# A state-space, long-convolution and mixture feed-forward kernel on one core: the start-up's order changed, the router's small tensors moved to PSUM, one large exponential cut in two

## The chip, the cores and the metric

The kernel runs on one core of one Trainium2 chip. The metric is the device time of one execution in microseconds (us), shorter being better. The five engines of the core work in parallel and meet through semaphores: TensorE (PE, matrix products), VectorE (DVE), ScalarE (ACT), GpSimd (POOL) and SyncE (SP, which issues the DMA transfers here). Each runs its own instructions strictly in the order in which they were written.

## The reference, cut to what matters

```
h = s4d_kernel(x)                    # 64 batch entries, 128 heads: [64, 128, 1024], from complex exponentials of dt*A
h = concat([cls, h], axis=1)         # one more row ahead: [64, 129, 1024]
K = s4_kernel(...)                   # one kernel of length 1024: sums over 64 roots, then an inverse FFT
h = h + causal_convolution(layernorm(h), K) + D * layernorm(h)
x = layernorm(h)
base   = x @ W_base.T + b_base                       # 1024 x 1024
gate   = sparsemax(x @ W_router.T + b_router)        # 8 experts
expert = ((x @ lora_A) * gate) @ lora_B              # 8 experts of rank 16
h = h + base + expert
```

All of it is float32.

## The kernel before, in words

The output has 64 x 129 rows of 1024. They are worked in 65 tiles: tile 0 holds the class row, which is the same for all 64 batch entries, and tiles 1 to 64 hold two heads each (2 x 64 = 128 rows). Every TensorE product that has to be exact is made of three: each operand is split into a high part (rounded to the fast float format) and a low part (what is left), and the helper `three` issues high x high, high x low, low x high. ScalarE writes the high parts and VectorE or GpSimd the low parts.

`step(t, par, turn)` is written once for each engine, and `steps` calls it for t = 0, 1, 2, then in a hardware loop (`Fori`, two steps in one pass), then for the last ones. "Step n" below means TensorE's step n. In step n TensorE does, in this order: the convolution of tile n as a block triangle (`triangle`, two banks of `p_a`) with sums of blocks (`t_sum`) and a correction `u`; the first of three parts of the feed-forward of tile n-1 (`feed_forward(.., 0)`), which also holds the low-rank and router columns; the two heads of the next tile (`p_b <- g, q`, semaphore `h1T`); the second and third part of the feed-forward. Inside the third part, after two of its eight blocks, it turns `hw`, the low-rank result times the gate (line L628), and waits before that for `gated` and for `h1lo`. Last come three small products with `lora_b` (`lb_hi`, `lb_lo`), which wait for `hw_split`.

VectorE's step: statistics of tile n (it waits for `h1_sb`), `centre`, `residual` (which needs `rs1` from GpSimd), statistics again, then `gate_step` (eight instructions on 8 to 128 columns, each of which waits for the one before), one `finish`, `low_h1` (the low part of the next tile's rows, semaphore `h1lo`), `phases` (eight more small instructions that end in `angles`), `hw_lo`, `products`, and three `finish`. ScalarE's step: the turned rows `h1_sb` (line L764), `high_g`, `x_to_psum`, `u_y`, the cut of `h2` (L783), `take_h1` and `high_h1`, `high_u`, `part_h1` (which sets off a DMA that turns the rows), `hw_hi`, `waves` (a sine of the angles), `h2_t` and `h2_hi`, `high_q`. GpSimd's step: `rs1`, `low_g` (`g_split`), `make_q`, `h2_bias` (L965), `rs2`, `make_u`, `low_u`, `make_powers`, `make_g`, `low_h2`.

Ahead of the steps stands the start-up. VectorE and GpSimd work out exponentials and the planes of the state-space kernel (`exp_poly`, `em1`, `planes_t`); TensorE sums over the 64 roots (L515, L516: 32 products that wait for `s4_v` and release `s4_sum`); VectorE turns these into the 1024 values of the kernel, which go out to memory and come back spread over the partitions (`t_rev`, semaphore `k_back`); TensorE reverses them (L532, `t_rev`), makes their running sum (`sum_of_kernel`, L465, `cum_mm`) and sums of their blocks (L536, `t_sum_s`). Between all this the eight row blocks of `W_base` are centred (`centre_w`: ScalarE 0 to 5, GpSimd 6 and 7), turned on TensorE (`turn_w`) and split (`high_w`, `low_w`).

`size` holds an exponential for every head. The first 16 heads (tiles 1 to 8) are made at the start. The room of the other 112 is used for loads until step 1; their arguments are made by VectorE in step 2 (L1270) and their exponential by ScalarE in step 2 (L804).

## Time and profile before

| what | value |
|---|---|
| median of three runs | 1474.72 us (1474.14 to 1478.35) |
| the profiled execution | 1477.94 us, of which its span is 1476.2 us |
| busy in the span: PE, DVE, ACT, POOL | 1433.8, 1194.3, 984.9, 1084.1 us |
| mean granted TensorE clock | 0.987 of full |

The span runs from the first to the last instruction of the profiled execution. In the timelines below each row is the start, the duration, the engine, the line, the operation, the tile that is written and those that are read, their forms and the number of instructions merged into the row; what stands in brackets is how long the engine was idle before it and what released it. A row of windows is a stretch, its length, the busy time of PE, PEld, DVE, ACT and POOL in it with their instructions, the granted TensorE clock as a share of full (0.5 is 1.2 GHz, 1 is 2.4 GHz), the DMA share and GB/s. `top_sums`, `tau`, `logit` are the router's small tensors, `h` stands for `h1` and `h2`, `early` for weight blocks 4 to 7, and `size` also for the loads that lie in its room.

### The profile page before, as it was taken

What the parts mean: (1) busy time and instruction counts of PE and PEld (TensorE: products, weight loads), DVE (VectorE), ACT (ScalarE), POOL (GpSimd) and SP (SyncE); (2) the same over time, 40 slices, a digit from 0 to 9 for tenths busy, and PEclk for the clock granted to TensorE, in tenths of its full rate; (3) what the DMA queues carried; (4) which work ended last, traced back from release to release, by engine and by line L of the source; (5) the groups of instructions that cost most, each with busy time, mean ns of one, the idle gap of its engine ahead of it and who ended that gap; (6) DMA issues with size and microseconds to landing.
All of it is one profiled execution on the core that took longest, in us unless ns stands there. A gap on an engine that the chain in (4) does not pass through costs nothing.

```text
span 1476.2 us, 26116 instructions
## 1 busy us (share of the span) xinstructions
PE 1433.8 (97%) x8487; PEld 1383.3 (94%) x8487; DVE 1194.3 (81%) x2417; ACT 984.9 (67%) x961; POOL 1084.1 (73%) x1279
## 2 busy tenths in 40 slices
PE   4888999999999999999999999999999999999998
PEld 3688999999999999999999999999999999999997
DVE  8877888888888888888888888888888888888853
ACT  8567666766766676676667667666766766676661
POOL 6775787777778777777877777787777778777851
PEclk7899999999999999999999999999999999999999
DMA  5133333333333333333333333333333333333341
GB/s 220 34 59 74 80 77 80 75 78 78 89 78 78 78 75 78 78 89 78 78 78 75 77 78 89 78 78 78 76 76 78 89 78 78 78 77 76 73 85 43
DMA packets 288981, 117.90 MB, mean 80 GB/s; under 512 B 269945, under 2 KB 278658, under 8 KB 288962
## 3 DMA queue, kind: packets, MB, share of 16 engines
q1 hardware_dynamic: 288962, 117.67, 33.0%
q8 instruction: 10, 0.16, 0.1%
q14 instruction: 9, 0.07, 0.0%
HBM read 16.71 MB, written 33.82 MB: 34 GB/s over the span
## 4 chain that ended last, share of the span: by engine, by line
PE 91%; DVE 6%; ACT 1%; issue 1%; DMA 0%; DVEq 0%; ACTq 0%
PE p_f L457 20%; PE p_f L458 20%; PE p_f L459 20%; PE p_a L457 7%; PE p_a L458 6%; PE p_a L459 6%; PE p_b L457 3%; PE p_b L459 3%; PE p_b L458 3%; PE p_a L474 2%; PE p_b L628 1%; DVE st L1157 1%; DVE h_halves L335 1%; ACT h L764 1%; DVE wa_lo L1128 0%
## 5 line engine op out<-in xcount | busy, mean ns | idle before, releaser
L457 PE MATMUL p_f<-wa_hi,h_hi 128*128 128x386 f32 (+1 forms) x1560 | 537.6, 345 | 2.3 <-issue 2.1
L458 PE MATMUL p_f<-wa_lo,h_hi 128*128 128x386 f32 (+1 forms) x1560 | 531.2, 341 | 0.0
L459 PE MATMUL p_f<-wa_hi,h_lo 128*128 128x386 f32 (+1 forms) x1560 | 530.4, 340 | 0.0
L1157 DVE BATCH_NORM_STATS2 st<-h 128x6 f32<-128x512 f32 x260 | 167.3, 685 | 183.2 <-ACT h L764 176.6
L457 PEld LDWEIGHTS p_f<-wa_hi,h_hi 128*128 128x128 f32 x1560 | 297.1, 190 | 6.1 <-issue 2.8
L458 PEld LDWEIGHTS p_f<-wa_lo,h_hi 128*128 128x128 f32 x1560 | 295.8, 190 | 3.0
L459 PEld LDWEIGHTS p_f<-wa_hi,h_lo 128*128 128x128 f32 x1560 | 294.6, 189 | 0.0
L783 ACT ACTIVATE h_t<-h 128x2048 uint16<-128x2048 uint16 x64 | 122.4, 1913 | 174.9 <-DVE h L1218 174.9
L913 POOL TENSOR_TENSOR g_a<-g_a,g_b 128x1024 f32<-128x1024 f32 x64 | 154.0, 2406 | 42.1 <-DVE g_b L1172 42.1
L887 POOL TENSOR_TENSOR power<-wave,size 128x128 f32<-128x128 f32 x64 | 29.6, 462 | 198.7 <-ACT wave L661 198.5
L932 POOL TENSOR_TENSOR h_lo<-h_t,h_hi 128x1024 fp32r<-128x1024 f32 x65 | 156.2, 2403 | 13.9 <-ACT h_hi L814 13.9
L811 ACT ACTIVATE h_t<-h_turned 128x2048 uint16<-128x2048 uint16 x64 | 162.9, 2545 | 0.3 <-DMA h_turned<-h_t 0.3
L764 ACT ACTIVATE h<-h_turned 128x2048 uint16<-128x2048 uint16 x64 | 162.8, 2543 | 0.0
L965 POOL TENSOR_TENSOR h_bias<-h,biases 128x1024 f32<-128x1024 f32 x65 | 156.3, 2405 | 6.8 <-DVE h L1218 6.8
L925 POOL TENSOR_TENSOR g_lo<-g_a,g_hi 128x1024 fp32r<-128x1024 f32 x64 | 153.6, 2401 | 1.6 <-ACT g_hi L717 1.6
L1180 DVE TENSOR_TENSOR top_sums<-biases,top 128x64 f32<-128x64 f32 x65 | 142.2, 2188 | 2.2
L457 PE MATMUL p_a<-t_hi,h_hi 128*128 128x512 f32 (+2 forms) x390 | 138.6, 355 | 3.8 <-DVE t_first L1295 2.1
L458 PE MATMUL p_a<-t_lo,h_hi 128*128 128x512 f32 (+2 forms) x390 | 132.4, 340 | 0.0
L459 PE MATMUL p_a<-t_hi,h_lo 128*128 128x512 f32 (+2 forms) x390 | 132.2, 339 | 0.0
L731 ACT ACTIVATE h_halves<-h_t 128x2048 uint16<-128x2048 uint16 x64 | 121.3, 1896 | 0.0
L1194 DVE SCALAR_TENSOR_TENSOR res<-p_f,rstd,h_bias 128x250 f32<-128x250 f32 (+2 forms) x195 | 105.0, 567 | 0.5
L1212 DVE SCALAR_TENSOR_TENSOR p_a<-neg_cum,mv,p_a 128x512 f32<-128x512 f32 x130 | 93.0, 753 | 13.1 <-PE p_b L459 5.0
(221 smaller groups left out, 3148.3 us busy)
## 6 DMA issues: line engine op xcount, KB each, us to landing
out<-res SPq DMA_DIRECT2D x129, 256.0 KB, 3.0
x_in<-in_x SPq DMA_DIRECT2D x64, 128.0 KB, 2.1
early<-in_w_base SPq DMA_DIRECT2D x4, 512.0 KB, 9.6
h_bias<-in_w_base SPq DMA_DIRECT2D x2, 512.0 KB, 6.2
res<-in_w_base SPq DMA_DIRECT2D x2, 512.0 KB, 8.1
h_turned<-h_halves SPq DMA_TRANSPOSE x64, 3.7
h_turned<-h_t SPq DMA_TRANSPOSE x64, 3.7
biases<-in_biases SPq DMA_DIRECT2D x1, 552.0 KB, 11.7
```

The costliest lines, as they stand in the source:

```text
L457: pe.matmul(o, x_hi, y_hi, start=start, stop=False)
L458: pe.matmul(o, x_hi, y_lo, start=False, stop=False)
L459: return pe.matmul(o, x_lo, y_hi, start=False, stop=stop)
L764: act.activation(halves_of(h1[:, :]), h1_turned[:, :, :].rearrange("p (r k) c -> p r (k c)", r=2), ACT.Copy)\
L783: act.activation(h2_halves.rearrange("p (r l) -> p r l", r=2), halves_of(h2[:, :]), ACT.Copy).then_inc(S["h2cut"], 1)
L811: act.activation(halves_of(flat_t(h2_t)), h2_turned[:, :, :].rearrange("p (r k) c -> p r (k c)", r=2), ACT.Copy)\
L913: pool.tensor_tensor(flat(g_a), flat(g_a), flat(g_b), ALU.add).then_inc(S["g_done"], 1)
L925: pool.tensor_tensor(flat(g_lo), flat(g_a), flat(g_hi).bitcast(F32), ALU.subtract).then_inc(S["g_split"], 1)
L932: pool.tensor_tensor(h2_lo[:, par, :, :], h2_t[:, :, :], h2_hi[:, par, :, :].bitcast(F32), ALU.subtract)\
L965: pool.tensor_tensor(h2_bias[:, par, :], h2[:, :], bias, ALU.add).then_inc(S["h2b"], 1)
L1157: ins = dve.bn_stats(st[:, s, half, :], src[:, 512 * half:512 * half + 512])
L1180: then(dve.tensor_tensor(top_sums[:, :, :], sparse[:, 0:E * E].rearrange("p (k i) -> p k i", k=E), bcast(top[:, :], 1, E), mul))
```

## The change

It leaves the arithmetic as it is and moves or recuts work:

1. The roots are summed in 16 products of 64 rows by 128 columns where there were 32 of 64 by 64, with one wait between the two groups of eight. The table `k_half` is laid out to fit.
2. In the start-up TensorE reverses the kernel ahead of the running sum and makes the sums of blocks inside step 0; ScalarE's and VectorE's queues follow that order, VectorE makes `products(1)` ahead of `phases(2)`, and the polynomial behind `em1` is cut in two and moved behind the kernel's values.
3. ScalarE centres weight blocks 6 and 7 too. GpSimd's and ScalarE's step 0 and step 1 are ordered anew, and so is `turn_w(5)`.
4. The exponentials of the other 112 heads are made in two halves: VectorE in steps 2 and 3, ScalarE in steps 3 and 4 and ahead of the cut of `h2`. Steps 3 and 4 are therefore written out, and the hardware loop begins at step 5.
5. `logit`, `top` and `tau` of `gate_step` lie in PSUM, in unused columns of the bank that also holds the router's columns.

```diff
-            for t in range(3):
+            for t in range(5):
                 step(t, t % 2, (t - 1) // 2)
-            with eng.Fori(1, TILES // 2 - 2) as i:
+            with eng.Fori(2, TILES // 2 - 2) as i:
...
             for q in range(NB):
-                for half in range(2):
-                    rows = slice(half * N, half * N + N)
-                    o = p_s[rows, NB * q:NB * q + NB].rearrange("p (j r) -> p j r", r=2)
-                    pe.matmul(o, inv_re[rows, q::NB], z[rows, :, 1:3], start=True, stop=False)
-                    last = pe.matmul(o, inv_im[rows, q::NB], z[rows, :, 0:2], start=False, stop=True)
+                half, nth = divmod(q, NB // 2)
+                rows = slice(half * N, half * N + N)
+                o = p_s[:, NB * q:NB * q + NB].rearrange("p (j r) -> p j r", r=2)
+                if q == NB // 2:
+                    last.then_inc(S["s4_half"], 1)
+                    pe.wait_ge(S["s4_half"], 1)
+                pe.matmul(o, inv_re[rows, nth::NB // 2], z[rows, :, 1:3], start=True, stop=False)
+                last = pe.matmul(o, inv_im[rows, nth::NB // 2], z[rows, :, 0:2], start=False, stop=True)
...
@@ ScalarE, end of the start-up
+            act.wait_ge(S["t_rev"], 1)
+            act.activation(t_hi[:, 0:6 * P], p_f[:, 0:6 * P], ACT.Copy).then_inc(S["t_hi_s"], 1)
             waves(1)
+            centre_w(6)
+            centre_w(7)
...
@@ ScalarE, step
-                if n == 1:
-                    high_g(2)
...
-                if nxt and (n is None or n >= 2):
+                if nxt and feed:
                     high_g(t + 1)
+                if n == 1:
+                    waves(3)
...
+                if n in (3, 4):
+                    act.wait_ge(S["size_rest"], n - 2)
+                    act.activation(rest[n - 3], rest[n - 3], ACT.Exp).then_inc(S["rest_done"], 1)
...
-                if n == 2:
-                    act.wait_ge(S["size_rest"], 2)
-                    act.activation(spare, spare, ACT.Exp).then_inc(S["rest_done"], 1)
...
@@ GpSimd, step
+                if n == 0:
+                    make_powers(2, 0)
                 if more:
                     make_q(t + 2, par)
...
                 if n == 0:
                     low_h2(0, 0)
+                    pool.wait_ge(S["ar_hi_s"], 1)
+                    pool.tensor_tensor(wa_lo[:, :, 0:AR], ar_raw, wa_hi[:, :, 0:AR].bitcast(F32), ALU.subtract).then_inc(S["ar_done"], 1)
                     make_g(2)
+                    make_rstd2(0, 0)
+                    low_q(2)
+                    low_g(2)
...
@@ VectorE, gate_step and step
-                then(dve.scalar_tensor_tensor(out=logit[:, :], in0=p_f[:, ER:AR], scalar=rstd2[:, prv, :], in1=b_router,
+                logit, top, tau = (p_f[:, 400 + i * E:400 + (i + 1) * E] for i in range(3))
+                then(dve.scalar_tensor_tensor(out=logit, in0=p_f[:, ER:AR], scalar=rstd2[:, prv, :], in1=b_router,
                                               op0=mul, op1=add))
-                then(dve.max(top[:, :], logit[:, :]))
+                then(dve.max(top, logit))
...
-                if n == 2:
-                    for at in (FIRST_HEADS, (FIRST_HEADS + H) // 2):
-                        hs = slice(at, at + (H - FIRST_HEADS) // 2)
-                        dve.tensor_tensor(size[:, hs, :], bcast(alpha[:, hs], 2, PW), bcast(powers[:, 0:PW], 1, (H - FIRST_HEADS) // 2),
-                                          mul).then_inc(S["size_rest"], 1)
+                if n in (2, 3):
+                    hs = slice(FIRST_HEADS + (n - 2) * REST, FIRST_HEADS + (n - 1) * REST)
+                    dve.tensor_tensor(size[:, hs, :], bcast(alpha[:, hs], 2, PW), bcast(powers[:, 0:PW], 1, REST),
+                                      mul).then_inc(S["size_rest"], 1)
```

GpSimd from the end of its step 0 into its step 1. Before (behind the `ISA` row stand `q_lo` and `g_lo` of tile 2, then `rs1` of tile 1):

```order
L932 TENSOR_TENSOR h_lo<-h_t,h_hi 128x1024 [waits w_tr,h2hi]
L913 TENSOR_TENSOR g_a<-g_a,g_b 128x1024 [waits g_prod]
L887 TENSOR_TENSOR power<-wave,size 128x128 [waits waves]
L891 TENSOR_TENSOR uw_prod<-power,planes_t 128x32 [waits g_step]
L891 TENSOR_TENSOR uw_prod<-power,planes_t 128x32
L894 TENSOR_TENSOR uw<-uw_prod 128x32 [waits g_step]
L319 ISA
L920 TENSOR_TENSOR q_lo<-q_a,q_hi 128x256 [waits h1T,q_hi_s]
L925 TENSOR_TENSOR g_lo<-g_a,g_hi 128x1024 [waits g_hi_s]
L948 TENSOR_TENSOR v_eps<-mv,eps 128x1 [waits h2_s,mvar1]
L950 TENSOR_TENSOR rstd<-v_eps,minus_half 128x1 [waits g_step]
```

Now (`v_eps` and `rstd` ahead of `q_lo` are `rs2` of tile 0, those behind the `ISA` row are `rs1` of tile 1):

```order
L912 TENSOR_TENSOR g_a<-g_a,g_b 128x1024 [waits g_prod]
L937 TENSOR_TENSOR v_eps<-mv,eps 128x1 [waits mvar2]
L939 TENSOR_TENSOR rstd<-v_eps,minus_half 128x1 [waits g_step]
L919 TENSOR_TENSOR q_lo<-q_a,q_hi 128x256 [waits h1T,q_hi_s]
L924 TENSOR_TENSOR g_lo<-g_a,g_hi 128x1024 [waits g_hi_s]
L886 TENSOR_TENSOR power<-wave,size 128x128 [waits waves]
L890 TENSOR_TENSOR uw_prod<-power,planes_t 128x32 [waits g_step]
L890 TENSOR_TENSOR uw_prod<-power,planes_t 128x32
L893 TENSOR_TENSOR uw<-uw_prod 128x32 [waits g_step]
L321 ISA
L952 TENSOR_TENSOR v_eps<-mv,eps 128x1 [waits h2_s,mvar1]
L954 TENSOR_TENSOR rstd<-v_eps,minus_half 128x1 [waits g_step]
```

The powers of tile 3 have moved behind `q_lo` and `g_lo` of tile 2, and `rs1` of tile 1 still stands behind both; `rs2` of tile 0 comes later than it did.

VectorE's `gate_step`, in every step. Before:

```order
L1177 SCALAR_TENSOR_TENSOR logit<-p_f,rstd,biases 128x8 [waits rs2,ar_mm]
L1179 MAX top<-logit 128x8 [waits v_step]
L1180 TENSOR_TENSOR top_sums<-biases,top 128x64 [waits v_step]
L1182 TENSOR_REDUCE tau<-top_sums 128x8 [waits v_step]
L1183 TENSOR_TENSOR tau<-tau,biases 128x8 [waits v_step]
L1184 TENSOR_REDUCE tau<-tau 128x1 [waits v_step]
L1185 TENSOR_SCALAR gate<-logit,tau 128x8 [waits v_step]
L1186 TENSOR_TENSOR hw<-p_f,gate 128x128 [waits v_step]
```

Now, in step 2, with the two rows behind `finish`:

```order
L1182 SCALAR_TENSOR_TENSOR p_f<-p_f,rstd,biases 128x8 [waits rs2,ar_mm]
L1184 MAX p_f<-p_f 128x8 [waits v_step]
L1185 TENSOR_TENSOR top_sums<-biases,p_f 128x64 [waits v_step]
L1187 TENSOR_REDUCE p_f<-top_sums 128x8 [waits v_step]
L1188 TENSOR_TENSOR p_f<-p_f,biases 128x8 [waits v_step]
L1189 TENSOR_REDUCE tau<-p_f 128x1 [waits v_step]
L1190 TENSOR_SCALAR gate<-p_f,tau 128x8 [waits v_step]
L1191 TENSOR_TENSOR hw<-p_f,gate 128x128 [waits v_step]
L1199 SCALAR_TENSOR_TENSOR res<-p_f,rstd,h_bias 128x250
L1210 TENSOR_TENSOR h_lo<-p_b,h_hi 128x2x8x64 [waits h1hi]
L1281 TENSOR_TENSOR size<-planes_t,powers 128x1792
```

None of the eight reads two tensors of SBUF of more than one column any more, and one half of the sizes follows where two did.

ScalarE around the exponential. Before, in step 2:

```order
L801 ACTIVATE hw_hi<-p_b 128x128 [waits o_mm,hwT]
L804 ACT_TABLE_LOAD
L804 ACTIVATE size<-size 128x3584 [waits size_rest]
L661 ACT_TABLE_LOAD [waits power_done]
L661 ACTIVATE wave<-angle 128x128 [waits angles]
```

Now, in step 3 (step 4 reads the same):

```order
L780 ACTIVATE u_y<-p_b 128x256 [waits u_added,y_mm]
L783 ACT_TABLE_LOAD
L783 ACTIVATE size<-size 128x1792 [waits size_rest]
L787 ACTIVATE h_t<-h 128x2048 [waits h2lo,h2_s]
L730 ACTIVATE h_t<-p_b 128x2x8x64 [waits h1T]
L725 ACTIVATE h_hi<-h_t 128x1024 [waits h1_t]
L669 ACTIVATE t_hi<-q_b 128x256 [waits u_done]
L734 ACTIVATE h_halves<-h_t 128x2048
L808 ACTIVATE hw_hi<-p_b 128x128 [waits o_mm,hwT]
L664 ACT_TABLE_LOAD [waits power_done]
L664 ACTIVATE wave<-angle 128x128 [waits angles]
```

The exponential has moved from behind `hw_hi` to behind `u_y`, a step later, and there are four loads of a function table where there were two.

## Rows read from the trace of the kernel before

**Rows 1.** The page, its first line.

```profile
span 1476.2 us, 26116 instructions
```

**Rows 2.** Windows from one step's start to the next: steps 2, 3 and 4.

```profile
93.12:119.06 25.94, 22.77 (x130) 21.62 (x130) 22.43 (x40) 18.44 (x16) 15.22 (x15) 0.96 0.32 58
119.06:143.35 24.29, 22.84 (x129) 21.33 (x129) 18.02 (x38) 17.21 (x18) 17.79 (x24) 0.97 0.34 71
143.35:164.80 21.45, 21.45 (x130) 20.89 (x129) 17.76 (x37) 14.85 (x15) 16.69 (x20) 1.00 0.39 80
```

**Rows 3.** What PE waited for over the whole span: total, times, longest.

```profile
PE p_b L628 <- DVE h_lo L1199: 3.5, 3, 1.8
PE p_f L457 <- DVE hw_lo L1276: 2.4, 1, 2.4
PE p_b L457 <- POOL g_lo L925: 2.1, 1, 2.1
```

**Rows 4.** Timeline of DVE in step 2.

```profile
104.99 2.40 DVE L1180 TENSOR_TENSOR top_sums<-biases,top 128x64 f32<-128x64 f32 x1
...
108.09 0.73 DVE L1185 TENSOR_SCALAR gate<-logit,tau 128x8 f32<-128x8 f32 x1
...
109.44 1.22 DVE L1199 TENSOR_TENSOR h_lo<-p_b,h_hi 128x1024 fp32r<-128x1024 f32 x1
110.57 3.95 DVE L1270 TENSOR_TENSOR size<-planes_t,powers 128x1792 f32<-128x1792 f32 x2
114.44 0.22 DVE L1142 TENSOR_TENSOR turn_f<-planes_t,powers 128x64 f32<-128x64 f32 x1
...
116.34 0.28 DVE L1276 TENSOR_TENSOR hw_lo<-p_b,hw_hi 128x128 fp32r<-128x128 f32 x1
```

**Rows 5.** Timeline of POOL beside the first of these.

```profile
104.90 2.41 POOL L965 TENSOR_TENSOR h_bias<-h,biases 128x1024 f32<-128x1024 f32 x1
```

**Rows 6.** Single lines of DVE, all instances: ns min/median/max, first and last start.

```profile
L1180 DVE TENSOR_TENSOR top_sums<-biases,top x65: 224/2401/2503, 84.3 to 1461.8; 128x64 f32<-128x64 f32 x65
L1185 DVE TENSOR_SCALAR gate<-logit,tau x65: 230/733/748, 85.6 to 1462.7; 128x8 f32<-128x8 f32 x65
L1172 DVE TENSOR_TENSOR g_a<-p_x,uw x64: 1212/1215/1219, 47.3 to 1407.7; 128x1024 f32<-128x1024 f32 x64
```

**Rows 7.** Timeline of ACT in steps 2 and 3, and in step 5.

```profile
105.92 1.06 ACT L722 ACTIVATE h_hi<-h_t 128x1024 fp32r<-128x1024 f32 x1
...
114.56 3.20 ACT L804 ACTIVATE size<-size 128x3584 f32<-128x3584 f32 x1 [1.84 <-DVE size L1270]
117.78 1.28 ACT L661 ACT_TABLE_LOAD   x1
...
173.63 1.91 ACT L783 ACTIVATE h_t<-h 128x2048 uint16<-128x2048 uint16 x1 [2.52 <-DVE h L1218]
...
183.12 0.31 ACT L661 ACTIVATE wave<-angle 128x128 f32<-128x128 f32 x1 [0.91 <-DVE angle L1152]
```

**Rows 8.** Windows at two places where the granted clock fell.

```profile
79.00:83.20 4.20, 4.20 (x16) 4.08 (x15) 4.06 (x8) 0.79 (x1) 3.53 (x7) 0.59 0.03 9
...
117.00:119.00 2.00, 2.00 (x9) 2.00 (x8) 2.00 (x3) 1.98 (x2) 0.00 (x0) 0.53 0.00 0
```

**Rows 9.** Timeline of the start-up, all engines, 34 to 48 us.

```profile
34.64 3.17 ACT L735 ACTIVATE h_turned<-h_t 128x128 f32<-128x128 f32 x8
...
37.87 3.78 PE L465 MATMUL p_b<-h_turned,ones 128*128 128x512 f32 x4
...
47.49 0.47 PE L457 MATMUL p_a<-t_hi,h_hi 128*128 128x512 f32 x1 [2.12 <-DVE t_first L1295]
```

**Rows 10.** Timeline of PE and ACT in step 1.

```profile
74.76 2.50 ACT L764 ACTIVATE h<-h_turned 128x2048 uint16<-128x2048 uint16 x1
...
78.10 0.47 PE L457 MATMUL p_b<-g_hi,q_hi 128*128 128x512 f32 x1 [2.06 <-POOL g_lo L925]
...
88.37 0.30 PE L628 MATMUL p_b<-ident,hw 128*128 128x128 f32 x1 [1.76 <-DVE h_lo L1199]
```

More of the change, by code:

```diff
@@ L1122, in _ @@
             dve.tensor_copy(k_rows, p_s[0:NB, 128:256]).then_inc(S["s4_ktc"], 1)
+            exp_poly(r, p, range(4, 8))
+            exp_scale(k, two)
+            tt(p, two, p, mul)
+            stt(em1, two, -1.0, p, add, add)
+            dve.sem_inc(S["em1_done"], 1)
             def low_w(i):
@@ L1244, in step @@
                         low_h1(1, p_b)
+                        low_w(5)
+                        centre_low_rank()
+                        products(2, 0)
                     if feed:
@@ L1259, in step @@
                 if n == 0:
-                    low_w(5)
-                    products(2, 0)
                     low_w(6)
@@ L1286, in _ @@
             low_w(1)
+            low_w(2)
             dve.wait_ge(S["turns"], 1)
             phases(1)
-            low_w(2)
             low_w(3)
-            own.start()
-            phases(2)
             dve.wait_ge(S["t_hi_s"], 1)
@@ L1296, in _ @@
             products(1, 1)
+            own.start()
+            phases(2)
             dve.wait_ge(S["t_sum_hi_s"], 1)
```

125 lines of the change are left out of this document (55 added, 70 removed).

## The prediction

> **What bounds the kernel now.** I read the windows from one step's start to the next first. Step 4 takes 21.45 us, and TensorE is busy for all of it at full clock; steps 2 and 3 take 25.94 and 24.29 us [rows 2]. I went on through the rows of TensorE and found none with a wait from step 4 to the start of step 64, so 60 steps are bound by TensorE's own products, and none of their number or size is changed. An edit can give time only ahead of 143.35 us, where step 4 begins, or behind the last loop. The waits of TensorE over the whole span say where: for the turn of `hw` (3.5 us in three waits), once for `hw_lo` (2.4 us) and once for `g_lo` (2.1 us) [rows 3]. All of them lie in steps 1 to 3. To them comes what the clock costs: behind such waits it was granted at half (0.53 and 0.59 in the windows shown) [rows 8].
>
> **Steps 2 and 3, the main term.** In step 2 VectorE makes both halves of the sizes (3.95 us) between `h_lo` and `phases`, so that `hw_lo` starts at 116.34 us [rows 4] and TensorE waits 2.4 us for it [rows 3]. ScalarE's exponential of 3584 columns (3.20 us, start at 114.56) and the table load behind it (1.28 us) [rows 7] make the next tile's rows late, and step 3 starts late on VectorE. Together the two steps are 4.49 + 2.84 = 7.3 us over step 4's 21.45 [rows 2]. What takes its place:
>
> - The gate. `top_sums` takes 2.40 us in step 2 [rows 4]. It reads two tensors in SBUF and is over (107.39) when GpSimd's `h_bias` is (107.31) [rows 5]; where nothing runs beside it, it takes 0.224 us [rows 6]. The last but one of the chain takes 0.73 us where it can take 0.23 [rows 4, 6]. The product `g_a<-p_x,uw`, which reads one operand in PSUM and one in SBUF and runs beside everything, stays within 1212 to 1219 ns [rows 6]. That is the form that `top_sums` gets. I take the free durations, so the chain is 2.2 + 0.5 = 2.7 us shorter; the bounds are nothing and 2.7.
> - The Trainium skill, SBUF — State Buffer, section "Who interferes with whom", says that a VectorE instruction with two SBUF inputs is blocked for the whole of a GpSimd instruction that reads SBUF, and one with at most one such input, outside the two-port modes, is not. By that rule the gate would be free of it, and the sum below would be the same as by the rows.
> - One half of the sizes now costs 3.95 / 2 = 1.98 us of VectorE in each of the steps 2 and 3, which is less than the 2.7 us that the gate gives back. In step 2 `h_lo` can then start when ScalarE's `h_hi` is over, at 106.98 [rows 7], and no longer at 109.44 [rows 4]. It ends about 108.2, the half at 110.1, `phases` (1.90 us from 114.44 to 116.34) [rows 4] at 112.0, and `hw_lo` at 112.3. TensorE wants `hw_lo` 20.2 us into its step (116.68 less its 2.4 and 0.8 us of wait in that step, less 93.12), at 113.3: 1.0 us of cover. The turn of `hw` is wanted at 110.0 and has `h_lo` at 108.2: 1.8 us of cover.
> - On ScalarE each half is a table load (1.28), an exponential of half the columns (1.6 to 1.7, from 3.20) and later a second table load (1.28) [rows 7]. The first two, 2.9 us, stand between `u_y` and the cut of `h2`, where ScalarE idled for 2.52 us in step 5 [rows 7]; 0.4 us stand out, and behind the cut it waits for TensorE's `h1T` anyway. The load ahead of `wave` falls into an idle time of 0.91 us [rows 7], and 0.4 us stand out there. I cost both at nothing; uncovered they would be 0.8 us a step.
>
> So I take steps 2 and 3 at 21.45 us each: 7.3 us less. The bounds are 5.2 (the gate isn't freed, below) and 7.3.
>
> **The start-up and steps 0 and 1.** I followed the new order through with the durations of the trace.
>
> - The roots: 32 products ran at half the array each. The 16 are of twice the width; by the rows of other small products they take between half the old time and the same. VectorE now comes to them earlier, since half of a polynomial has moved away, and the kernel's values are out about 2 us sooner. But ScalarE's eight blocks of the running sum start at 34.64 [rows 9] because ScalarE has been busy until then, so that doesn't reach `cum_mm`. `em1` is about 2 us later, and GpSimd's planes with it.
> - The reversal no longer stands behind the running sum's 3.78 us. Step 0's first product, at 47.49 before and behind a wait of 2.1 us for `t_first` [rows 9], starts near 44: the turn of block 3 ends at 38.3, the reversal at 40.2, the running sum at 43.9.
> - Most of it is given back. The sums of blocks now stand inside step 0, and ScalarE makes `high_w(5)` and `h2_t` ahead of what step 1's first product waits for. I get 61.3 for that product, 1.2 us sooner than before.
> - ScalarE now makes `g_hi` of tile 2 behind the turned rows `h` (74.76, 2.50 us) [rows 10] and not ahead. These come 1.5 us sooner, at 73.3, so `g_hi` is over at 76.8 and GpSimd's `g_lo` at 79.2. TensorE's product, at 78.10 before, starts at 79.2: 1.1 us later. GpSimd makes `rs1` of tile 1 behind `g_lo` and the powers, near 81.3, which is as late as before within 0.4 us.
> - The turn of `hw` in step 1, at 88.37 [rows 10], is bound by ScalarE's `take_h1` and `high_h1` behind `h2`. I get 88.1. The work between has 1.1 us less room, but there were 1.8 us of wait behind it [rows 10], and these cover it.
>
> So step 2 starts 0.3 us sooner, at 92.8. This is a difference of long chains, and I give it from 1.5 us sooner to 2.5 later (a second stretch at half clock of the kind in [rows 8], 4.20 us at 0.59, costs 1.7 us).
>
> **The rest.** The end: TensorE waits for the last tile's rows, and the gate isn't in that chain. Two steps more are written out; I cost that at nothing, since the copies run once.
>
> **The sum.** 7.3 + 0.3 = 7.6 us. The profiled span 1476.2 becomes 1468.6 [rows 1], and the profiled execution's 1477.94 becomes 1470.3. That execution is 3.2 us above the median of the runs, 1474.72, so I forecast 1467.1 us.
>
> **The rivals.**
>
> - *The start-up gives nothing or takes some* (0.14). The later `g` product of step 1 leaves TensorE idle for 4.6 us, where it was 2.1 us; a second stretch at half clock or a later `hw` then puts step 2 at 94.5 to 95.5. Gain 5 to 6, time about 1469.5. For it: the clock fell after shorter waits too [rows 8].
> - *The roots are quick* (0.10). If the 16 products take half the time, VectorE goes on 1 us sooner and `low_w(0)`, the turn, the reversal and the running sum move with it. Gain about 9.5, time 1465.2.
> - *The table switches don't fit* (0.09). By the rows a load costs 1.28 us and nothing behind it: the exponential ends at 117.76, the load starts at 117.78 [rows 7]. If each of the four switches cost as much again, ScalarE would be about 1.7 us late twice in steps 3 and 4, about 1 us of it would reach TensorE at each, with a stretch of half clock, and 4 us of the gain would go: 1471. The Trainium skill, ScalarE: Activation LUTs, section "What ACT_TABLE_LOAD costs", gives 1283 ns for the load and some 1380 ns more for a drain with it; the first the trace shows, the second it doesn't.
> - *PSUM doesn't free the gate* (0.05). Then the chain stays 4.4 us, `hw` waits 0.8 to 0.9 us in each of the steps 2 and 3, and `hw_lo` 0.3. Gain 5.4, time 1469.3.
> - *The gate in PSUM is slower* (0.04), the case on the other side. It runs in 64 steps. The room that step 4 has, which shows no wait of TensorE [rows 2], holds for a chain as long as it is now. If the eight instructions took longer than now by more than that room, the turn of `hw` would come late in every step. From 0.12 us a step on, the whole gain is used up; 0.2 us a step are 12 us, less 7.6: 1479. Against it: `g_a<-p_x,uw` reads PSUM without a spread [rows 6].
>
> **How the numbers follow.** The forecast has 0.58: within 0.7 us of 7.6 for the steps and 1.5 for the start-up, 1465.5 to 1469.5. The range 1463.5 to 1471.3 takes in the quick roots, the start-up's loss, the unfreed gate and half of the table case. What a measurement of this kernel can tell from no change is about 0.3%, 4.4 us; the border is 1470.3. Faster: 0.57 + 0.10 + 0.05 and most of the others, 0.76. Within: 0.20. Slower: 0.04.
>
> **What would show it.** Steps 2 and 3 at 21.4 to 21.6 us each and no wait of TensorE in them for `hw_lo` or the turn of `hw`; `top_sums` at 0.2 to 0.3 us in every step; step 2 near 92.8; the product of `g` and `q` of step 1 near 79; an exponential of about 1.7 us in steps 3 and 4 with no gap in TensorE's row behind it; all later steps at 21.45. It is wrong if a later step is longer, if step 2 starts after 96, or if steps 3 or 4 show waits.

## The result, and the profile after

The changed kernel takes 1467.01 us (median of 6 runs, 1466.73 to 1468.45); the kernel before took 1475.45 in the same comparison (6 runs, 1473.34 to 1478.35). The ratio is 0.9947, with a 95% interval from 0.9935 to 0.9958. The kernel is faster, by 8.4 us between the medians and by 7.8 us (6.2 to 9.6) by the ratio. 1467.1 was forecast. The total was right, but two of its parts were not, and the rest of this document is mainly about those.

The windows of steps 2, 3 and 4 of the kernel after (they answer to [rows 2]):

```profile
93.53:115.39 21.86, 21.70 (x129) 20.79 (x129) 18.24 (x38) 14.32 (x15) 17.60 (x19) 1.00 0.29 67
115.39:137.29 21.90, 21.70 (x129) 20.79 (x129) 18.27 (x38) 18.60 (x18) 17.63 (x19) 1.00 0.33 79
137.29:158.73 21.44, 21.44 (x129) 20.86 (x129) 17.69 (x39) 18.77 (x18) 16.61 (x20) 1.00 0.35 82
```

Steps 2 and 3 are 43.76 us together where they were 50.23. What TensorE waited for over the whole span ([rows 3]; total, times, longest; the waits of the start-up are left out):

```profile
...
PE p_b L461 <- issue: 3.9, 2, 3.3
...
PE p_a L461 <- ACT h_t L793: 1.7, 1, 1.7
...
PE p_f L461 <- DVE hw_lo L1287: 0.6, 3, 0.2
...
PE p_b L631 <- DVE h_lo L1210: 0.3, 1, 0.3
```

The turn of `hw` (L631) waits once for 0.3 us where it waited 3.5 us in three waits, `hw_lo` has shrunk from 2.4 us to three waits of 0.2 (in steps 1, 2 and 3), and the wait of `g` and `q` in step 1 has grown to 3.3. VectorE in step 2 ([rows 4]) with two rows of GpSimd beside it, then the router's two lines over all instances ([rows 6]):

```profile
105.52 0.22 DVE L1185 TENSOR_TENSOR top_sums<-biases,p_f 128x64 f32<-128x64 f32 x1
...
107.52 1.23 DVE L1210 TENSOR_TENSOR h_lo<-p_b,h_hi 128x1024 fp32r<-128x1024 f32 x1
108.58 0.73 POOL L838 TENSOR_TENSOR q_b<-h_t 128x256 f32<-128x256 f32 x1
108.66 2.54 DVE L1281 TENSOR_TENSOR size<-planes_t,powers 128x1792 f32<-128x1792 f32 x1
109.84 1.95 POOL L844 TENSOR_TENSOR t_lo<-q_b,t_hi 128x256 fp32r<-128x256 f32 x1 [0.53 <-ACT t_hi L669]
111.12 0.76 DVE L1146 TENSOR_TENSOR turn_f<-planes_t,powers 128x64 f32<-128x64 f32 x1
...
113.55 0.28 DVE L1287 TENSOR_TENSOR hw_lo<-p_b,hw_hi 128x128 fp32r<-128x128 f32 x1
```

```profile
L1185 DVE TENSOR_TENSOR top_sums<-biases,p_f x65: 220/220/222, 85.0 to 1450.7; 128x64 f32<-128x64 f32 x65
L1190 DVE TENSOR_SCALAR gate<-p_f,tau x65: 225/226/227, 85.9 to 1451.6; 128x8 f32<-128x8 f32 x65
```

The gate's long instruction went from a median of 2401 ns to 220 and no longer varies. Now the steady part and the end. The first two rows are of the kernel before: step 4 to the start of step 64, and from there to the end. The other two are the same stretches after:

```profile
143.35:1433.02 1289.67, 1289.67 (x7681) 1250.72 (x7681) 1061.45 (x2143) 878.08 (x839) 978.48 (x1128) 1.00 0.33 79
1433.02:1476.20 43.18, 36.21 (x205) 35.25 (x204) 15.65 (x40) 8.30 (x7) 8.08 (x7) 0.95 0.19 49
```

```profile
137.29:1423.69 1286.40, 1286.40 (x7681) 1252.47 (x7681) 934.41 (x2145) 870.67 (x843) 981.11 (x1128) 1.00 0.33 79
1423.69:1465.00 41.31, 34.68 (x205) 33.74 (x204) 15.32 (x40) 8.21 (x7) 8.10 (x7) 1.00 0.20 51
```

So the spans differ by 11.2 us (1476.2 and 1465.0): 6.06 ahead of step 4, 3.27 in the sixty steps that the prediction had called untouched, and 1.87 at the end. The medians differ by 8.4, because the profiled execution of before was some 2.5 us above its median and that of after was not above its own (1466.73 against 1467.01).

Where the steps of the kernel before lose in the steady part is seen in two neighbouring windows, steps 21 and 22; most later steps alternate like these. Up to about 440 us they had all been 21.44 to 21.46:

```profile
508.24:529.71 21.47, 21.47 (x129) 20.84 (x129) 17.78 (x37) 14.63 (x15) 16.36 (x20) 1.00 0.33 79
529.71:551.26 21.55, 21.55 (x130) 20.84 (x129) 17.88 (x37) 14.63 (x15) 16.36 (x20) 1.00 0.33 79
```

After, every step is 21.44. The busy time of TensorE's products shows no gap in either kernel: 0.1 us in 21 is hidden under their modelled ends. The rows of its weight loads (PEld) do show the wait. This is the only line of what PEld waited for from 165 to 1430 us in the kernel before; the kernel after has none:

```profile
PEld p_b L628 <- DVE h_lo L1199: 4.3, 21, 0.2
```

It is the turn of `hw`, which waits for `h_lo` 21 times, 4.3 us in total. Here are `h_lo`, the turn, and the product behind it, in step 21 (which starts at 508.24) and in step 22 (529.71):

```profile
523.66 1.21 DVE L1199 TENSOR_TENSOR h_lo<-p_b,h_hi 128x1024 fp32r<-128x1024 f32 x1
524.98 0.28 PE L628 MATMUL p_b<-ident,hw 128*128 128x128 f32 x1
525.01 0.42 PE L457 MATMUL p_f<-wa_hi,h_hi 128*128 128x386 f32 x1
...
545.21 1.21 DVE L1199 TENSOR_TENSOR h_lo<-p_b,h_hi 128x1024 fp32r<-128x1024 f32 x1
546.47 0.14 PEld L628 LDWEIGHTS p_b<-ident,hw 128*128 128x128 f32 x1 [0.18 <-DVE h_lo L1199]
546.47 0.33 PE L628 MATMUL p_b<-ident,hw 128*128 128x128 f32 x1
546.56 0.42 PE L457 MATMUL p_f<-wa_hi,h_hi 128*128 128x386 f32 x1
```

In step 21 `h_lo` is over 16.63 us into the step and the product starts at 16.77; in step 22 these are 16.71 and 16.85, and the step is 0.08 us longer. All 59 steps follow this: where `h_lo` is over by 16.62 they take 21.44 to 21.46 us, at 16.75 they take 21.59 to 21.60. In step 4, which the prediction read, it was over at 15.92. In the kernel after it is over near 14.97 in nearly every step.

The start-up did not go as told. Step 0's first product is at 46.90 ([rows 9] has 47.49; 44 was forecast), that of step 1 at 63.03 (61.3), and step 2 starts at 93.53 (92.8), 0.4 later than before and not 0.3 sooner. The reason stands in the rows of TensorE at the roots. The kernel before had them at 20.39 to 24.35; this is the kernel after, rows from both of its groups of eight products (a row is one product, in two records):

```profile
20.18 0.63 PE L525 MATMUL p_f<-h_t,h 64*128 64x8 f32 x2 [1.50 <-DVEq L1069]
20.66 0.61 PE L526 MATMUL p_f<-h_t,h 64*128 64x8 f32 x2
...
23.46 0.61 PE L526 MATMUL p_f<-h_t,h 64*128 64x8 f32 x2
24.13 0.63 PE L525 MATMUL p_f<-h_t,h 64*128 64x8 f32 x2
...
27.42 0.61 PE L526 MATMUL p_f<-h_t,h 64*128 64x8 f32 x2
```

One product of 64x128 comes every 0.47 us, so the 16 take 7.8 us (the next product starts at 27.96) where the 32 took 4.0. The granted clock plays no part in it: it is 1.00 from 20.2 to 21.2 us and 0.50 from 22 to 23, with the same 0.47 us. VectorE sat idle for the sums:

```profile
28.12 0.39 DVE L333 TENSOR_TENSOR h_t<-p_f,h_t 128x16 f32<-128x16 f32 x2 [5.01 <-PE p_f L526]
```

### The profile page after: what moved, and what is told of

Its sections match the earlier page's. It is cut to its first block, busy times and chain, and to the rows that moved or that the text cites. A ratio compares the mean times of both kernels' runs of the same rounds, so it can differ in the third digit from the quotient of the medians.

```text
span 1465.0 us, 25996 instructions
## 1 busy us (share of the span) xinstructions
PE 1428.0 (97%) x8455; PEld 1382.8 (94%) x8455; DVE 1064.3 (73%) x2417; ACT 976.5 (67%) x966; POOL 1087.8 (74%) x1277
## 3 DMA queue, kind: packets, MB, share of 16 engines
HBM read 16.71 MB, written 33.82 MB: 34 GB/s over the span
## 4 chain that ended last, share of the span: by engine, by line
PE 91%; DVE 5%; ACT 2%; issue 1%; DMA 0%; POOL 0%; DVEq 0%; POOLq 0%; SPq 0%
PE p_f L461 20%; PE p_f L462 20%; PE p_f L463 20%; PE p_a L461 6%; PE p_a L462 6%; PE p_a L463 6%; PE p_b L461 3%; PE p_b L463 3%; PE p_b L462 3%; PE p_a L485 2%; PE p_b L631 0%; DVE h_halves L337 0%; DVE wa_lo L1132 0%; ACT h_t L787 0%; ACT h L767 0%
## 5 line engine op out<-in xcount | busy, mean ns | idle before, releaser
L1223 DVE SCALAR_TENSOR_TENSOR p_a<-neg_cum,mv,p_a 128x512 f32<-128x512 f32 x130 | 97.6, 755 | 67.7 <-PE p_b L463 60.0
L1210 DVE TENSOR_TENSOR h_lo<-p_b,h_hi 128x1024 fp32r<-128x1024 f32 x64 | 78.4, 1225 | 64.3 <-ACT h_hi L725 63.6
L780 ACT ACTIVATE u_y<-p_b 128x256 f32<-128x256 f32 x65 | 24.8, 382 | 138.6 <-PE p_b L463 138.5
```

## The experiments

Twelve kernels were run, in three groups (e1 to e4, e5 to e8, e9 to e12). The kernel before was timed beside each group: 1475.49, 1475.13 and 1477.20 us, so ratios and not times are compared across groups. "Step 0" and "step 2" are where these start in the one profiled execution, "5 to 63" is the sum of these 59 steps, and "end" is from the start of step 64 to the end of the span, which is known to 0.1 us.

| kernel | median | ratio (95%) | step 0 | step 2 | steps 2, 3 | step 4 | 5 to 63 | end |
|---|---|---|---|---|---|---|---|---|
| before | | | 47.49 | 93.12 | 50.23 | 21.45 | 1268.22 | 43.18 |
| after | 1467.01 | 0.9947 (0.9935 to 0.9958) | 46.90 | 93.53 | 43.76 | 21.44 | 1264.96 | 41.31 |
| e1 before, gate and halves | 1466.67 | 0.9942 (0.9928 to 0.9955) | 47.57 | 92.05 | 43.62 | 21.44 | 1264.96 | 42.83 |
| e2 before, gate | 1472.07 | 0.9977 (0.9968 to 0.9986) | 47.61 | 92.10 | 48.24 | 21.44 | 1264.56 | 43.26 |
| e3 before, halves | 1473.43 | 0.9985 (0.9976 to 0.9994) | 47.68 | 93.61 | 46.37 | 22.51 | 1266.13 | 43.08 |
| e4 after, 32 products | 1465.96 | 0.9936 (0.9922 to 0.9949) | 44.22 | 90.84 | 43.72 | 21.44 | 1264.96 | 43.24 |
| e5 e4, half by half | 1466.42 (one run) | | 46.62 | 93.55 | 43.44 | 21.43 | 1264.96 | 41.22 |
| e6 after, 16 side by side | 1464.13 | 0.9931 (0.9918 to 0.9945) | 44.03 | 91.15 | 43.49 | 21.44 | 1264.96 | 41.26 |
| e7 e4, end filled | 1464.91 | 0.9933 (0.9920 to 0.9947) | 44.21 | 92.34 | 43.65 | 21.44 | 1264.96 | 41.51 |
| e8 after, gate in SBUF | 1475.02 | 0.9993 (0.9984 to 1.0002) | 47.18 | 96.15 | 46.41 | 22.54 | 1266.98 | 41.32 |
| e9 e6, halves last | 1465.40 | 0.9927 (0.9913 to 0.9940) | 44.24 | 91.10 | 43.15 | 21.86 | 1264.96 | 41.23 |
| e10 e6, two waits filled | 1463.99 | 0.9913 (0.9900 to 0.9927) | 44.16 | 90.83 | 43.72 | 21.46 | 1264.96 | 41.33 |
| e11 e9 and e10 | 1465.36 | 0.9919 (0.9905 to 0.9932) | 44.25 | 92.41 | 43.30 | 21.86 | 1264.96 | 41.37 |
| e12 after, sizes whole | 1471.12 | 0.9961 (0.9947 to 0.9975) | 46.95 | 95.41 | 47.43 | 21.43 | 1264.96 | 42.87 |

### e1, e2, e3: which part earns it

e2 is the kernel before with the gate's part of the diff and nothing else, e3 the kernel before with the halves and the five written steps, e1 has both and keeps its own start-up.

```
-        logit, top, tau, gate = (sb(n, [P, E]) for n in ("logit", "top", "tau", "gate"))
+        gate = sb("gate", [P, E])                                              # e1, e2
...
+                logit, top, tau = (p_f[:, 400 + i * E:400 + (i + 1) * E] for i in range(3))
...
-            for t in range(3):
+            for t in range(5):                                                 # e1, e3
...
+                if n in (3, 4):
+                    act.wait_ge(S["size_rest"], n - 2)
+                    act.activation(rest[n - 3], rest[n - 3], ACT.Exp).then_inc(S["rest_done"], 1)
...
```

> The kernel before with the gate's small tensors in PSUM and the sizes in halves, its own start-up and roots kept. Theory A (the gain is made in steps 2 and 3 and, by the gate, in the later steps; the new start-up nets nothing because its slow roots eat what its order gives): step 2 starts at 93.1 us, steps 2 and 3 take 21.4 to 22.0 us each, all later steps 21.44, and the median is within 1.5 us of the changed kernel's 1467. Rival B (the new order of the start-up is part of the gain, because it leaves each queue with more room ahead of step 2): steps 2 and 3 keep waits of 1 us or more and the median is 1469 to 1472.

> The kernel before with logit, top and tau in PSUM and nothing else. Theory A (the 0.1 us by which every second step was longer from about step 18 on came from the gate's instructions standing behind GpSimd's): top_sums 0.22 us in every step, steps 5 to 63 all at 21.44 us, which is 3.3 us of the profiled span; in step 2 h_lo starts near 107 instead of 109.4, so TensorE waits less than 0.5 us for hw_lo there, while step 3 stays 1 to 3 us late by the exponential of 3584 columns. Together 5 to 8 us, median 1467 to 1470. Rival B (the alternating steps are a state of one execution, or come from the code of the loop that starts two steps earlier): the later steps keep 21.45 and 21.59, and the gate gives 2.5 to 4 us in steps 2 and 3 alone, median 1471 to 1473.

> The kernel before with the sizes in halves (steps 3 and 4 written out, the loop from step 5) and the gate left in SBUF. Theory A: top_sums stays at 2.4 us in step 2 and the turn of hw waits 0.8 us in each of the steps 2 and 3, hw_lo 0.3 to 1; steps 2 and 3 together are 4 to 5.5 us shorter than before's 50.2, and later steps keep alternating between 21.45 and 21.59. Median 1470 to 1472. Rival B (the later steps' gain comes from the loop that begins two steps later): later steps all at 21.44, median 1467 to 1468.

e1 came out as theory A had it: 1466.67 us, the whole gain, without the new start-up. Its step 2 starts 1.1 us sooner than in the kernel before, and so does e2's (92.10). That isn't the gate: step 0, which has none, took 15.0 us in the kernel before and 13.4 in e1, and the windows of its middle, first before and then e1, show the clock (in both fences the last but two number). e3, which keeps the old gate, has 0.73 there and a step 0 of 15.0; e2 has 1.00 and 13.4:

```profile
48.00:54.00 6.00, 6.00 (x33) 5.70 (x32) 5.03 (x8) 2.25 (x3) 3.88 (x6) 0.72 0.00 0
```

```profile
48.00:54.00 6.00, 6.00 (x47) 5.78 (x46) 5.96 (x8) 2.36 (x3) 3.85 (x4) 1.00 0.00 0
```

e2 confirmed the cause in the steady part: 21.43 to 21.44 us in every step, with nothing else changed. The table agrees: the three kernels with the gate in SBUF (before, e3, e8) take 1266.1 to 1268.2 us for these steps, the eleven with it in PSUM 1264.6 to 1265.0. But its steps 2 and 3 gained 2.0 us, and its median is 2 us above theory A's range. I had expected `hw_lo` in time once the gate was short. The row of TensorE in step 2 says otherwise, and that of VectorE why:

```profile
114.85 0.58 PE L457 MATMUL p_f<-lb_hi,hw_hi 128*128 128x250 f32 x1 [2.21 <-DVE hw_lo L1277]
```

```profile
107.67 5.03 DVE L1271 TENSOR_TENSOR size<-planes_t,powers 128x1792 f32<-128x1792 f32 x2
```

The two halves took 3.95 us in [rows 4], where GpSimd had nothing to do beside them, and take 5.03 here. They read two tensors in SBUF, as `top_sums` did, and they have moved forward to where GpSimd runs: its `q_b` (107.60 to 108.34) and its `t_lo` (108.87 to 110.82), which takes 1.95 us here and took 0.73 in the kernel before.

e3 gained 2.1 us, less than either theory gave, and its windows show who is left behind: with the gate in SBUF, steps 2, 3 and 4 are 23.14, 23.23 and 22.51. Each of the two edits alone leaves the other's stall: 3.4 and 2.1 us alone, 8.8 together. In the steady part e3 was neither alternative: most steps are 21.45 to 21.48 and it doesn't alternate. That before alternated for most of its length may therefore be a matter of that execution. What the gate costs there is 0.02 us a step in e3 (1266.13 against 1264.96) and 0.055 in before.

### e8, e12: the same two, taken out of the changed kernel

e8 puts the gate's small tensors back into SBUF (the first two lines of the cut above, the other way round), e12 makes the sizes whole in step 2 again.

> The changed kernel with the gate's small tensors back in SBUF. Theory A (the gate in PSUM gave 1.1 us in step 1, about 3.5 us in steps 2 to 4 and 0 to 3 us in the later ones): top_sums at 2.4 us in steps 2 and 3, steps 2 to 4 at 23.1, 23.2 and 22.5 us as in e3, later steps 21.46 to 21.5; step 2 starts at 94 to 95; median 1472 to 1474, that is, most of the change's gain goes. Rival B (with ScalarE's and GpSimd's new order the gate no longer meets GpSimd's instructions): within 2 us of the changed kernel's 1467.

> The changed kernel with the sizes made whole in step 2 as before (VectorE's two halves and ScalarE's 3584 columns there), the gate left in PSUM. Theory A (the sizes in halves are worth 5 us once the gate is free, as from e2 to e1): steps 2 and 3 together 48.0 to 48.6 us, later steps 21.43 to 21.44, median 1471 to 1472.5. Rival B (the new order of ScalarE's queue hides the whole exponential): steps 2 and 3 together under 46, median under 1469.5.

Both went theory A's way. By its median e8 takes the whole gain away, 1 us more than I gave it: no difference from the kernel before can be told (0.9993, 0.9984 to 1.0002). That overstates it. The runs of both kernels lie in two groups some 1.5 us apart (e8: 1473.2 to 1473.6 and 1475.0 to 1475.2; the changed kernel: 1466.7 to 1467.0 and 1468.4), and e8 is 6.5 us above it in the lower group and 6.7 in the upper. Steps 2 to 4 are 23.15, 23.26 and 22.54, a repeat of e3; the later steps are 21.47 on average. In the profiled executions that is 3.8 and 2.0 us more than in the changed kernel. In e12 steps 2 and 3 come to 47.4, 0.6 under the range given; the median is in its range. Its profiled execution (1473.85) is 2.7 us above that median, and its step 2 starts 1.9 us later than the changed kernel's, though nothing was changed ahead of it: in both e8 and e12 TensorE ran two stretches of step 1 at half clock (near 63 to 67 and 80 to 87 us), where the changed kernel had one (79 to 83).

### e4, e5, e6: the roots

```
e4: the kernel's 32 products and table of before
...
e5 (on e4)
-            for q in range(NB):
-                for half in range(2):
+            for half in range(2):
+                for q in range(NB):
...
e6 (on the changed kernel)
-            for q in range(NB):
-                half, nth = divmod(q, NB // 2)
+            for i in range(NB):
+                nth, half = divmod(i, 2)
...
+                at = (p_s[:, 0:32], p_x[:, 256:288])[half]
...
-                if q == NB // 2:
-                    last.then_inc(S["s4_half"], 1)
-                    pe.wait_ge(S["s4_half"], 1)
...
+            link(dve.tensor_copy(p_s[:, 32:64], p_x[:, 256:288]))     # VectorE, behind s4_sum
```

> The changed kernel with the roots summed in 32 products of 64 rows by 64 columns, as before. Theory A (the 16 products took 7.7 us where the 32 took 4.0, and everything in the start-up stood behind them): VectorE goes on near 24.4 instead of 28.1 us, step 0's first product is at 43 to 44 instead of 46.9, step 2 starts at 90 to 92 instead of 93.5, and the median is 1463.5 to 1465.5. Rival B (the start-up is bound by ScalarE's and GpSimd's queues behind that, so that sooner values wait for em1, the planes and the turned rows): step 0's first product comes sooner but step 2 starts at 93 to 93.6, median 1466.5 to 1467.5.

> The changed kernel with 32 products of 64 rows by 64 columns for the roots, but first the sixteen of one half of the rows and then the sixteen of the other (e4 alternates the halves after every two). Theory A (in e4 two 64 by 64 products, one on each half of the array's rows and columns, run side by side; that is why 32 of them take 4.0 us): the 32 products now take 7 to 8 us, the same as the 16 wide ones. Rival B (the time of a small product goes by its columns alone, 0.12 us for 64 and more for 128): they still take 4.0 us.

> The changed kernel's 16 products of 64 rows by 128 columns, the two halves of the rows alternating after every two products, the second half's results in another PSUM bank (copied beside the first's by one more small VectorE instruction), so that no wait stands between them. Theory A (products side by side need their own rows and their own columns of the array; the wide ones share all columns): they take 7.2 to 7.6 us, 0.3 less than in the changed kernel by the wait, and step 2 starts at 93.2 to 93.6. Rival B (different rows are enough, and the changed kernel lost it only because it summed one half after the other): 3.8 to 4.2 us, step 2 at 90.8 to 91.3, median near 1466.

In e4 step 0 starts 2.7 us sooner than in the changed kernel, and step 2 too (90.84 against 93.53); its median missed the range by 0.5 us. Its profiled execution had a stretch at half clock at the end (below), which the changed kernel's had not; that and the roots' 2.7 us account for the two spans. The ratios alone don't tell the two kernels apart (0.9936 and 0.9947, with intervals that overlap). In e5 the same 32 products, half by half, take from 20.31 to 27.6 us. Only where the halves meet do two products (four records) stand in one row:

```profile
23.69 0.41 PE L522 MATMUL p_f<-h_t,h 64*64 64x8 f32 x4
23.93 0.41 PE L523 MATMUL p_f<-h_t,h 64*64 64x8 f32 x4
24.20 0.38 PE L522 MATMUL p_f<-h_t,h 64*64 64x8 f32 x2
```

That is theory A: alone, such a product takes 0.24 us, and two side by side take the same. On e6 theory A fell. I had said that products side by side need columns of their own too. They don't; those of 64x128 share all columns and run in pairs:

```profile
20.29 0.40 PE L523 MATMUL p_f<-h_t,h 64*128 64x8 f32 x1 [1.58 <-DVEq L1067]
20.30 0.40 PE L523 MATMUL p_x<-h_t,h 64*128 64x8 f32 x1
...
24.14 1.97 PE L505 MATMUL p_b<-ident,res 128*128 128x128 f32 x8
```

The 16 are over in 3.85 us. So the width isn't what cost the changed kernel its 3.8 us, nor the wait between the groups (0.2 us, 23.93 to 24.13). The order was: eight products on one half of the rows, then eight on the other. e5 shows this with the order alone changed. e6 changed the order and put the second half's results in another bank, so whether the wide products also pair within one bank isn't shown. The Trainium skill says this in TensorE: Matmul & The Clock Gate, section "Part 3: Packing small matmuls — row/col tiling": a weight load overlaps products in flight only when it goes to another row group. The rows of e5 and e6 agree.

### e7, e9, e10, e11: what is left

```
e7 (on e4), e10 with sixteen of 256 columns
+                if n == TILES + 1:
+                    for i in range(8):
+                        pe.matmul(p_x[:, :], t_hi[:, 0:P], t_hi[:, 0:512], start=True, stop=True)
...
e10 (on e6), ahead of the product of g and q
+                    if n == 1:
+                        for i in range(24):
+                            pe.matmul(p_b[:, 0:256], t_hi[:, 0:P], t_hi[:, 0:256], start=True, stop=True)
e9 (on e6): the block "if n in (2, 3)" of VectorE stands behind the three finish
e11: e9 and e10
```

> e4 with eight products of 128x512 on resident data, whose result nobody reads, ahead of the last step's wait for the turned rows, so that TensorE works through most of the 2.2 us in which it waited. Theory A (the last step loses 1.5 us because the clock falls to half behind that wait, and whether it falls differs from kernel to kernel: not in the changed kernel, but in e1, e2, e3 and e4): the clock stays at full to the end, the last step of e4 (43.2 us with what follows) becomes 41.3 to 41.8, median 1464.2 to 1464.8. Rival B (the clock falls all the same, or the products push the real ones back): median 1465.7 to 1467.

> e6 with VectorE's half of the sizes (steps 2 and 3) moved from ahead of phases to behind the last finish of the step, where VectorE idled for 2.8 us in the changed kernel. Theory A (the 0.4 us by which steps 2 and 3 are longer than 21.44 in the changed kernel come from hw_lo, which stands behind the half and is 0.2 us late): no wait for hw_lo, steps 2 and 3 at 21.44 to 21.5 each (43.49 in e6 becomes 42.9 to 43.0), median 0.5 us under e6's 1464.1. Rival B (the half is then late for ScalarE's exponential, or delays the next tile's rows): steps 3 and 4 get longer by 0.5 us or more and nothing is gained.

> e6 with products on resident data, whose result nobody reads, in two waits of TensorE: 24 of 128x256 in step 1 ahead of the product of g and q (a wait of 3.2 us), and 16 at the end ahead of the last step's rows (1.8 to 2.2 us). Theory A (each stretch at half clock costs 1.4 to 1.7 us and follows a wait; filling the wait keeps the clock): full clock from 76 to 84 us and to the end; step 2 starts at 89.2 to 89.8 instead of 91.15; median 1462.0 to 1463.0, and the runs lie within 1 us of each other where those of e6 lay in two groups 1.5 us apart. Rival B (the clock falls anyway, or the time saved is taken up by the next wait, for h_lo or hw_lo): step 2 starts at 90.8 or later, median 1463.7 or more.

> e9 and e10 together. If the two are independent: the sum of their gains, median 1461.5 to 1462.5; if the half of the sizes only fills what the clock leaves idle, no better than e10.

e7 did what theory A said of the end: from 43.24 to 41.51 us, at full clock. Its median is 0.1 above the range given; by the ratios it is 0.4 us better than e4 (0.9933 against 0.9936), well inside the intervals, so the gain at the end rests on the profiled executions. Windows of e4, from the start of step 64 and behind its wait, and then of e7, at the start of step 1 and from step 64 on:

```profile
1420.96:1464.20 43.24, 36.22 (x205) 35.28 (x204) 15.31 (x40) 8.33 (x7) 8.10 (x7) 0.93 0.26 49
1443.33:1447.96 4.63, 4.63 (x18) 4.63 (x19) 0.00 (x0) 0.00 (x0) 0.00 (x0) 0.63 0.33 89
```

```profile
60.33:64.00 3.67, 3.67 (x15) 3.38 (x16) 3.67 (x4) 2.36 (x3) 0.93 (x2) 0.59 0.02 4
1422.39:1463.90 41.51, 36.52 (x213) 35.22 (x212) 15.32 (x40) 8.32 (x7) 8.17 (x7) 0.99 0.26 51
```

The first of e7's rows is a stretch in which e4 runs the same instructions, behind the same wait of 1.7 us, at full clock. e7 ran it at 0.59, and its step 2 starts 1.5 us later. e7 also ran 77 to 84 us at 0.51, which e6 and e10 below price at 0.3 us there, so most of the 1.5 us is the first stretch's. e10 and e11 show that one alone: up to step 2 they have the same instructions, both ran 77 to 84 us at full clock, and step 2 starts at 90.83 and at 92.41. The same stretch in e10, then in e11:

```profile
60.29:64.00 3.71, 3.71 (x28) 3.57 (x29) 3.71 (x4) 3.01 (x4) 0.95 (x2) 1.00 0.00 0
```

```profile
60.38:64.00 3.62, 3.62 (x13) 3.33 (x14) 3.62 (x4) 2.36 (x3) 0.86 (x2) 0.53 0.00 0
```

In e10 the filling kept the clock at full in step 1, as meant, but step 2 starts at 90.83, 0.3 us sooner than in e6 and not 1.4 to 2. Theory A had the mechanism and not the value (this is what rival B had said): what the clock gave back goes into a wait for `h_lo`, which e6 doesn't have. Nor did the groups go: four of its runs lie within 0.3 us and the fifth 1.4 us above them. The product of `g` and `q`, and the turn of `hw`:

```profile
76.90 0.47 PE L461 MATMUL p_b<-g_hi,q_hi 128*128 128x512 f32 x1 [0.45 <-issue]
85.63 0.30 PE L635 MATMUL p_b<-ident,hw 128*128 128x128 f32 x1 [1.76 <-DVE h_lo L1215]
```

e9 shortened steps 2 and 3 from 43.49 to 43.15 and lengthened step 4 from 21.44 to 21.86: nothing gained. The half of the sizes now meets two instructions of GpSimd. It starts while `g_a` runs and takes 2.82 us, and the low part of the turned rows, which starts behind it, takes 4.19:

```profile
111.79 2.43 POOL L910 TENSOR_TENSOR g_a<-g_a,g_b 128x1024 f32<-128x1024 f32 x1 [1.02 <-DVE g_b L1175]
113.28 2.82 DVE L1291 TENSOR_TENSOR size<-planes_t,powers 128x1792 f32<-128x1792 f32 x1
114.17 4.19 POOL L929 TENSOR_TENSOR h_lo<-h_t,h_hi 128x1024 fp32r<-128x1024 f32 x1
```

Elsewhere the last takes 2.4 us. The ends fit turns taken one after the other: `g_a` is over at 114.22, half of [rows 4]'s 3.95 us behind that is 116.20 (measured 116.10), and 2.4 us behind 116.10 is 118.5 (measured 118.36). e11 added nothing to e10, as its second alternative had it.

The lowest ratio is e10's, 0.9913; those of e6, e7, e9 and e11 lie inside or next to its interval, and its median differs from e6's by 0.1 us while the kernel before was 2 us slower beside it. So e6, the 16 products side by side, is the version that I would keep: 2.9 us under the changed kernel by the medians and 2.4 by the ratios, whose intervals overlap (0.9918 to 0.9945 and 0.9935 to 0.9958). The times alone don't prove it; the profile shows 2.4 us of it (step 2 starts at 91.15 and not at 93.53).

## Why the prediction was right, and where it was not

- **Steps 2 and 3.** "So I take steps 2 and 3 at 21.45 us each: 7.3 us less." Measured: 43.76, 6.5 less, inside the bounds. e1, e2 and e3 show that both edits are needed. The size of the step was off by 0.4 us in each of the two, and one of the prediction's own signs of being wrong, a wait in step 3, did show (0.2 us for `hw_lo`). `hw_lo` was to be ready at 112.3, 19.2 us into step 2, and was over at 113.83, 20.3 us into it: the half of the sizes took 2.54 us and not 1.98, and the first instruction of `phases` 0.76 and not 0.22, 1.1 us together. The rows of step 2 above show both behind GpSimd's: the half starts at 108.66 while `q_b` runs until 109.31, and 1.98 us from there is 111.29 (it was over at 111.20); `phases` starts at 111.12 while `t_lo` runs until 111.79. I had priced both by [rows 4], where GpSimd ran nothing beside them. The cover was a little wrong too: 116.68 less 2.4, 0.8 and 93.12 is 20.4 and not 20.2, and in a step without waits TensorE wants `hw_lo` at 20.0.
- **The gate.** Freed as told, to 220 ns, in all 65 steps; and the case that PSUM is slower is out. One reading was loose: not every `top_sums` of 0.224 us in the kernel before had nothing beside it. The one at 1358.20 us started 0.01 us ahead of `h_bias` and ran freely. The Trainium skill, SBUF — State Buffer, section "Who interferes with whom", held for the gate. It held too for what followed in `size`, to which I didn't apply it.
- **The 60 steps.** "So 60 steps are bound by TensorE's own products" is the step that failed. I read step 4 and looked for waits in the rows of TensorE's products in the rest. There were none to be seen, and still the steps lost 3.3 us in this execution; e2, e3 and e8 show that the gate was the cause. The path was the turn of `hw` behind `h_lo`: in step 4 `h_lo` was over 0.8 us ahead of the turn, and from step 18 to step 58 nothing was left of this in every second step. Comparing the first step's length with the mean over all of them (1289.67 / 60 = 21.49 against 21.45) would have shown it, and so would the waits of the weight loads (21 for `h_lo`, 4.3 us).
- **The roots.** "By the rows of other small products they take between half the old time and the same": they took nearly twice the old time (7.8 us against 4.0). I counted products and widths and didn't see that the old order had two of them running side by side. That is where the start-up's gain went, 2.7 us of it (e4). The new order of the start-up by itself brings about 1 us, by one execution of each kernel: step 2 starts at 90.84 in e4 and at 92.05 in e1, and e1 ran a stretch of step 1 at half clock that e4 did not (worth 0.3 us by e6 and e10).
- **The start-up as a whole.** 0.3 us sooner was forecast and 0.4 later measured, within the bounds given. It looks smaller than it is, because the profiled execution of before had lost 1.1 us by the clock in step 0 (against e1 and e2): beside these the changed kernel's step 2 starts 1.5 us late, the roots' 2.7 less the new order's 1.
- **The table switches.** The exponential of step 3 and the two loads fit where they were put. In step 3 the load takes 1.28 us, the exponential stands right behind it, and the cut of `h2` still finds 0.67 us of idle time:

```profile
121.77 1.28 ACT L783 ACT_TABLE_LOAD   x1
123.06 1.71 ACT L783 ACTIVATE size<-size 128x1792 f32<-128x1792 f32 x1
125.44 1.91 ACT L787 ACTIVATE h_t<-h 128x2048 uint16<-128x2048 uint16 x1 [0.67 <-DVE h L1229]
```

- **The sum.** A gain of 7.6 us was forecast and 8.4 measured. Terms short by 1.5 us (6.06 up to step 4) were made good by the steady part, up to 3.3, and by an end without a drop of the clock, 1.9, neither of which was in the sum. The forecast of the time also started from a median of three runs, 1474.72, where six gave 1475.45. That the median fell within 0.1 us of the forecast is chance. That it fell in the range is so in part: the 3.3 us that the sum left out stand against the 2.7 us that the roots took.

What stays open is how much the gate costs the kernel before in a usual execution. Its runs lie 3.6 to 5 us apart in three comparisons (1.5 in the fourth) and those of e2 1.7, which would fit a gate that sometimes meets GpSimd badly, but only one execution of it was looked into.

## What to carry to other kernels

Where an engine is busy all the time, compare the length of the steps over the whole run before calling them bound: a tenth of a microsecond in every second step left no wait in the rows of TensorE's products, and over sixty steps it cost 3.3 us here. Ask for the waits of the weight loads too, and look in a late step, not only in the first, at how early each piece that TensorE is about to need is ready. The small products here cost by their weights' columns and by what ran beside them, so ask which rows of the array two neighbours use before merging them, and alternate the halves. And when a VectorE instruction with two operands in SBUF is taken out of the way, look at which one moves into its place beside GpSimd.
